# Cross-attention with a ternary MLP: the short last tiles share a stage slot, and the context is loaded in two transfers

### What does this kernel compute?

```python
def xattn(x, y):                       # x: layernormed [16, 256, 128], y: context [16, 1601, 96]
    q = (x @ wq + bq).reshape(B, Sq, H, D).transpose(0, 2, 1, 3)
    k = (y @ wk + bk).reshape(B, -1, H, D).transpose(0, 2, 1, 3)
    v = (y @ wv + bv).reshape(B, -1, H, D).transpose(0, 2, 1, 3)
    attn = softmax(einsum('bhqd,bhkd->bhqk', q, k) / sqrt(D))
    return einsum('bhqk,bhkd->bhqd', attn, v).transpose(0, 2, 1, 3).reshape(B, Sq, E) @ wo + bo

x = x + xattn(layernorm(x), ctx)
# FFN: activations rounded to 8 bits per row, weights to -1, 0, 1 times a scale
x = x + bitlinear(silu(bitlinear(xn, w_gate)) * bitlinear(xn, w_up), w_down)   # xn = layernorm(x)
```

### What was edited?

The column range of 65 keys (k3) and the value tile of 65 keys, which is now step 0 of the values, are made in one stage slot at unit 15: the keys into the first columns of the bank, the values into the columns from 256 on (`SQ`); VectorE takes both and then frees the stage once. The other value steps follow at units 17, 35 and 43, and the second up product goes from unit 43 to 41; the slot at unit 45 is gone. The context comes in two transfers: its first 512 columns, then x, then the remaining 1089 columns. At the start, the spreading of the second key range goes ahead of the load of the second context. On VectorE the order of takes follows the slots, and `scale_h(1)` goes behind the last take of values.

```diff
-V_STEPS = [list(range(t, min(t + 4, TILES))) for t in range(0, TILES, 4)]
+V_STEPS = [[TILES - 1]] + [list(range(t, t + 4)) for t in range(0, TILES - 1, 4)]
...
-STAGE_AT = {"k0": 1, "down": 3, "k1": 5, "out1": 7, "o": 9, "wo": 11, "k2": 13, "k3": 15, "v0": 17, "x": 19,
-            "q": 21, "xq": 23, "gate0": 25, "up0": 29, "bound": 31, "flag": 33, "v1": 35, "gate1": 37,
-            "v2": 41, "up1": 43, "v3": 45, "out0": 49}
+STAGE_AT = {"k0": 1, "down": 3, "k1": 5, "out1": 7, "o": 9, "wo": 11, "k2": 13, "v0_k3": 15, "v1": 17, "x": 19,
+            "q": 21, "xq": 23, "gate0": 25, "up0": 29, "bound": 31, "flag": 33, "v2": 35, "gate1": 37,
+            "up1": 41, "v3": 43, "out0": 49}
...
+        v_stage = [stage[:, SQ:BANK]] + [stage] * (len(V_STEPS) - 1)
...
                 sp.wait_ge(v_made, len(V_STEPS) * n)
-                sp.dma_start(y_t[0:DC, :], ctx_t[n]).then_inc(y_loaded, DMA)
+                sp.dma_start(y_t[0:DC, 0:BANK], ctx_t[n][:, 0:BANK]).then_inc(y_head_loaded, DMA)
                 sp.dma_start(x_in[:, :, :], x_view[n]).then_inc(x_loaded, DMA)
+                sp.dma_start(y_t[0:DC, BANK:SK], ctx_t[n][:, BANK:SK]).then_inc(y_loaded, DMA)
...
+            spread_k(0, 0, 1)
             load(1)
-            spread_k(0, 0, 1)
...
                 elif i == 0:
+                    pe.wait_ge(y_head_loaded, DMA * n)
+                elif i == 1:
                     pe.wait_ge(y_loaded, DMA * n)
...
+                    if prep and u == STAGE_AT["v0_k3"]:
+                        make_k(n, len(CHUNKS) - 1, stage_use(b, "v0_k3"))
+                        make_v(n, 0, None)
...
+                last_range = i == len(CHUNKS) - 1
+                if last_range:
+                    dve.wait_ge(v_made, len(V_STEPS) * n + 1)
...
+                if not last_range:
+                    taken.then_inc(stage_free, 1)
...
                     take_k(n, 3)
+                    take_v(n, other, 0)
...
-                    take_v(n, other, 0)
+                    take_v(n, other, 1)
...
-                    take_v(n, other, 1)
+                    take_v(n, other, 2)
...
                     take_gate(f, 1)
-                if prep:
-                    take_v(n, other, 2)
                     take_up(f, 1)
                     largest_h(1)
-                    scale_h(1)
...
                 if prep:
                     take_v(n, other, 3)
                 if mlp:
+                    scale_h(1)
                     round_h(1)
```

More of the change, by code:

```diff
@@ L242, in build @@
         y_loaded = sem("y_loaded")
+        y_head_loaded = sem("y_head_loaded")
         y_first = [sem(f"y_first{i}") for i in range(len(SPLITS))]
@@ L586, in make_v @@
             def make_v(n, i, use):
-                bank = v_first[i] if is_first(n) else stage
+                bank = v_first[i] if is_first(n) else v_stage[i]
                 if use is not None:
@@ L789, in iteration @@
                     score_unit(b, par, u)
-                    for i in range(len(CHUNKS)):
+                    for i in range(len(CHUNKS) - 1):
                         if prep and u == (FIRST_AT if is_first(b) else STAGE_AT)[f"k{i}"]:
                             make_k(n, i, stage_use(b, f"k{i}"))
-                    for i in range(len(V_STEPS)):
+                    if prep and u == STAGE_AT["v0_k3"]:
+                        make_k(n, len(CHUNKS) - 1, stage_use(b, "v0_k3"))
+                        make_v(n, 0, None)
+                    for i in range(1, len(V_STEPS)):
                         if prep and u == STAGE_AT[f"v{i}"]:
@@ L877, in take_k @@
                 dve.wait_ge(k_made, len(CHUNKS) * n + (i + 1))
+                last_range = i == len(CHUNKS) - 1
+                if last_range:
+                    dve.wait_ge(v_made, len(V_STEPS) * n + 1)
                 dve.tensor_scalar(k32[:, c:c + w], stage[:, 0:w], 1.0, None, ALU.mult, ALU.max,
                                   accum_out=k_ends[:, 0, i:i + 1])
-                dve.tensor_scalar(k_parts[:, TOP, c:c + w], stage[:, 0:w], 1.0, None, ALU.mult, ALU.min,
-                                  accum_out=k_ends[:, 1, i:i + 1]).then_inc(stage_free, 1)
+                taken = dve.tensor_scalar(k_parts[:, TOP, c:c + w], stage[:, 0:w], 1.0, None, ALU.mult, ALU.min,
+                                          accum_out=k_ends[:, 1, i:i + 1])
+                if not last_range:
+                    taken.then_inc(stage_free, 1)
                 dve.drain().then_inc(k_copied, 1)
@@ L936, in take_v @@
                 dve.wait_ge(v_made, len(V_STEPS) * n + (i + 1))
-                for dst, src in v_places(stage, par, i):
+                for dst, src in v_places(v_stage[i], par, i):
                     last = dve.tensor_copy(dst, src)
@@ L1302, in iteration @@
                     take_gate(f, 1)
+                    take_up(f, 1)
+                    largest_h(1)
                 else:
                     ternary_weights()
-                if prep:
-                    take_v(n, other, 2)
[L1307 to L1311, removed]
-                    scale_h(1)
-                else:
                     skip(1)
```

### What does the profiler show before the change?

How to read it: one execution, slowest core, us unless ns; L and a number is a source line. 1 busy time by engine, 2 the same in 40 slices (tenths; PEclk the granted TensorE clock), 3 DMA queues, 4 the chain that set the end, 5 groups by cost and what they waited for, 6 DMA issues and landing times.

```text
span 946.0 us, 20727 instructions
## 1 busy us (share of the span) xinstructions
PE 876.1 (93%) x7866; PEld 318.9 (34%) x7866; DVE 489.7 (52%) x1670; ACT 804.5 (85%) x876; POOL 188.1 (20%) x223
## 2 busy tenths in 40 slices
PE   6699999999999999999999999999999999999982
PEld 5333333333333333333333333333333333333221
DVE  6153654646455465655546565454656555464335
ACT  1399898989989898898999889889998989999980
POOL 2122222111222211222221122222012222201000
PEclk8699999999999999999999999999999999999995
DMA  7977465567655557755556676545767555575000
GB/s 132 176 124 125 87 96 97 99 90 119 109 89 89 99 89 102 111 92 104 92 103 99 102 115 96 97 90 95 109 102 113 91 103 93 94 108 76 2 16 8
DMA packets 99565, 90.66 MB, mean 96 GB/s; under 512 B 25549, under 2 KB 95838, under 8 KB 99418
## 3 DMA queue, kind: packets, MB, share of 16 engines
q1 hardware_dynamic: 81610, 84.73, 53.5%
q10 hardware_dynamic: 16404, 3.97, 3.9%
q0 software_dynamic: 1440, 0.51, 0.5%
HBM read 60.04 MB, written 25.18 MB: 90 GB/s over the span
## 4 chain that ended last, share of the span: by engine, by line
PE 53%; ACT 24%; DMA 12%; issue 7%; DVE 2%; DVEq 1%; ACTq 0%; POOLq 0%; POOL 0%
ACT probs L540 23%; PE acc L692 22%; PE scores L676 13%; DMA y_t<-ctx_t 11%; PE stage L584 6%; PE stage L593 6%; ACT gate_tanh L545 2%; PE stage L761 1%; PE stage L720 1%; PE stage L609 1%; DMA q_rows<-s_scratch 1%; PE stage L705 1%; PE stage L603 1%; PE stage L841 1%; PE stage L744 0%
## 5 line engine op out<-in xcount | busy, mean ns | idle before, releaser
L540 ACT ACTIVATE probs<-scores 128x1024 f32<-128x1024 f32 (+1 forms) x832 | 784.8, 1044 | 95.0 <-PE scores L676 88.9
L692 PE MATMUL acc<-probs,v_ones 128*18 128x512 f32 (+1 forms) x3328 | 443.0, 601 | 0.6 <-issue 0.3
L676 PE MATMUL scores<-q_rows,k_rows 50*128 50x256 bf16 (+1 forms) x3328 | 266.0, 274 | 25.7 <-ACT probs L540 14.4
L676 PEld LDWEIGHTS scores<-q_rows,k_rows 50*128 50x128 bf16 (+1 forms) x3328 | 124.7, 96 | 406.4 <-ACT probs L540 340.1
L469 POOL TENSOR_TENSOR k_rest<-k,k_parts 128x512 f32<-128x512 f32 (+1 forms) x47 | 52.9, 1126 | 313.4 <-DVEq L998 307.9
L448 POOL TENSOR_TENSOR rstd<-var_eps,minus_half 128x2 f32<-128x2 f32 x32 | 22.8, 712 | 362.2 <-DVE var_eps L949 362.2
L692 PEld LDWEIGHTS acc<-probs,v_ones 128*18 128x18 f32 (+1 forms) x3328 | 58.5, 96 | 96.3 <-issue 49.4
L878 DVE TENSOR_SCALAR_CACHE_REDUCE k<-stage 128x512 f32<-128x512 f32 (+1 forms) x60 | 34.4, 573 | 107.7 <-PE stage L584 107.7
L584 PE MATMUL stage<-y_t,kv_sb 97*128 97x512 f32 (+1 forms) x120 | 58.1, 567 | 15.5 <-DMA y_t<-ctx_t 15.4
L938 DVE COPY v_ones<-stage 128x256 f32<-128x256 f32 (+1 forms) x120 | 39.2, 368 | 50.3 <-PE stage L593 50.1
L593 PE MATMUL stage<-kv_sb,y_t 97*128 97x128 f32 (+1 forms) x390 | 58.6, 289 | 0.0
(11 more groups left out here) (131 smaller groups left out, 566.8 us busy)
## 6 DMA issues: line engine op xcount, KB each, us to landing
k_rows<-k_scratch SPq DMA_DIRECT2D x192, 128.0 KB, 4.8
k_rows<-k_scratch SPq DMA_DIRECT2D x96, 144.2 KB, 7.2
k_scratch<-k_parts SPq DMA_DIRECT2D x32, 384.0 KB, 5.5
y_t<-ctx_t SPq DMA_DIRECT2D x15, 600.4 KB, 7.9
k_scratch<-k_parts SPq DMA_DIRECT2D x16, 432.8 KB, 3.2
q_rows<-q_scratch SPq DMA_DIRECT2D x96, 64.0 KB, 2.3
q_scratch<-q_parts SPq DMA_DIRECT2D x16, 192.0 KB, 3.8
x_in<-x SPq DMA_DIRECT2D x16, 128.0 KB, 7.8
```

Of the source, the lines that this page charges most:

```text
L540: act.activation(probs[0:n, probs_slot(par, u), :], scores[0:n, SLOTS[par][u], :], ACT.Exp, scale=SCORE_SCALE).then_inc(exped, 1)
L676: last = pe.matmul(scores[0:KEYS[t], SLOTS[par][u], a * BANK + i * SQ:a * BANK + (i + 1) * SQ], k_rows[rows, par, p, t * P:t * P + KEYS[t] ...
L692: last = pe.matmul(acc[32 * c:32 * c + VW, :], v_ones[0:n, par, t, g * STRIPS + c, :], pair, start=(t == 0), stop=(t == TILES - 1))
```

### What were the times without the change?

| | |
|---|---|
| time, median of 3 runs | 953.52 us (948.62 to 954.66) |
| profiled execution | 947.86 us, span 946.0 us |
| granted TensorE clock, mean | 0.974 of full speed |
| TensorE (PE) busy | 876.1 us, 93% |
| ScalarE (ACT) busy | 804.5 us, 85% |
| VectorE (DVE) busy | 489.7 us, 52% |
| chain that ended last, by engine | PE 53%, ACT 24%, DMA 12%, issue 7% |
| chain, the context's transfer (y_t<-ctx_t) | 11% of the span |
| context: 15 transfers of 600.4 KB (KB of 1024 bytes) | 7.9 us from issue to landing, median |
| key rows: 192 transfers of 128 KB | 4.8 us |
| key scratch: 32 transfers of 384 KB | 5.5 us |

### Did it help?

Faster: a run takes 1.1% less time than it did.

The kernel after takes 942.67 us (median of 6 runs, 938.58 to 943.42), the kernel before beside it 953.65 us (948.62 to 955.01). The ratio is 0.9886, 95% interval 0.9853 to 0.992. The profiled executions stand only 5.1 us apart (942.81 and 947.86 us), since that of before is faster than all of its six timed runs; so the traces are used here for where time goes, and the timed runs for how much.

The account below looks back on a forecast made before the run. The prediction took TensorE to bound the kernel where the change acts, with ScalarE following. From 953.5 us it took off 15.4 us of context waits and added 2 us lost to ScalarE, giving 940 us; it predicted 940.5 us, range 934 to 949.

Parts of the forecast that it names:

- The first key product waits for its context, 15.4 us in all, and the change removes this.: Next batch's first key product on TensorE waits 13 of 15 times, about 1.2 us each; the change removes this.
- The issue should come about 1.3 us sooner: Context load's issue, after its last reader moves from unit 45 to the full value step at 43: about 1.3 us sooner.
- The first transfer should land about 3 us sooner by itself.: Context load: first transfer, 192 of 600 KB, lands about 3 us sooner, estimated from the page's landing times.
- The short tile's 0.4 us moves from unit 45 to unit 15, and both lie on the chain.: TensorE at units 45 and 15: the short tile's 0.4 us only moves, so nothing on TensorE is saved.
- the strongest way to the other side: VectorE's stage chain late, TensorE waits at units 17 to 25, 1.5 us per batch: about 961 us; slower by over 1%: 0.05.
- the additional copy on VectorE costs nothing: VectorE, before the stage is free again: one more copy of about 0.35 us, used two units later, should cost nothing.
- Some of the gained time will be lost where ScalarE becomes the limit, 2 us in all.: Single exponentials on the chain in batches without the wait: 0.1 to 0.2 us lost per batch, 2 us in all.

### Why was the prediction right in the sum and wrong in some of its steps?

**The main cause.** The kernel became 1.1% faster because the context's first 512 columns are a transfer of their own. That change alone took 930.4 us beside 950.2 us for the kernel before (ratio 0.9809, interval 0.9768 to 0.985). The new slots, that is the places among a batch's 52 units of scores where the other products are made (the merged slot at unit 15 and the order behind it), gave part of it back. Alone they made the kernel slightly slower, 952.0 us (ratio 1.0029, interval 1.0005 to 1.0053). With all the rest of the change and the slots of before it took 935.6 us (ratio 0.9839), and the full change 942.7 us (0.9886); these two intervals overlap a little, but the traces show 54.54 us and 55.06 us from one batch's first key product to the next's. The order at the start, changed alone, had no effect (950.8 us, ratio 1.0012, interval 0.9982 to 1.0042).

**"The first key product waits for its context, 15.4 us in all, and the change removes this."** Right. The waits fell to 5.2 us, and where the split stood alone to 2.1 us, with 54.49 us a batch instead of 55.55 us. Over the 12 batches from the third on that is 12.7 us, and the waits in them fell by 11.6 us; most of the rest, 1.4 us, is a fall of the clock behind one of the waits, told below. So the waits were no slack: their end came back in full.

**"The issue should come about 1.3 us sooner", counted as part of the gain.** It came 1.2 us sooner with the slots alone (8.91 us ahead of the key product instead of 7.74 us), and it brought no time: that kernel took 952.0 us (ratio 1.0029), with 14.6 us of waits. This is the first step that failed. A second buffer for the context, with its load issued 3 us sooner, settled why: the load then landed 10.6 us after its issue instead of 7.9 us, and the time stayed (949.98 us, ratio 0.9998). The load stands behind six transfers of 144 KB of key rows, with the DMA engines full for most of the way; from the first issue of these six to the landing of the context it took 14.0 us before, 14.1 us with the new slots alone and 13.8 us with the second buffer.

**"The first transfer should land about 3 us sooner by itself."** The mechanism was right and the size was off: 6.2 us instead of 7.9 us with the split alone, so 1.7 us. The estimate came from the landing times of other transfers, none of which stood behind these six key-row transfers; that this is what made it too large is likely but was not tried. It was mostly enough, since the mean wait was 1.2 us.

**"The short tile's 0.4 us moves from unit 45 to unit 15, and both lie on the chain."** This is the second step that failed, and it hid the cost. The chain of waits ran through both, but ScalarE set the pace at unit 45: from unit 41 to 49 it took 7.93 us with the short product at 45 and 7.92 us without it. At unit 15 TensorE sets the pace, and there the product costs 0.22 us, since part of it lies over the key product in front. The new order also put the 1.1 us value product from unit 41, where TensorE was ahead, to unit 43; with it back at 41 that stretch fell from 8.17 to 7.92 us.

**"The merged slot makes the stage's chain on VectorE late, so that TensorE waits at units 17 to 25 for 1.5 us per batch", the strongest way to the other side.** It did not happen. From the value product at unit 17 to the product at unit 41 it takes 24.62 us with the merged slot and 24.60 us without it. That the additional copy on VectorE costs nothing was right.

**"Some of the gained time will be lost where ScalarE becomes the limit, 2 us in all."** This is the third step that failed: more was lost, and for another reason. With the split alone nothing was lost. The new slots are what costs, 0.52 us a batch in the traces, so about 6 us in the 12 steady batches. By the timed runs, each beside its own kernel before, it is some 4.5 us (ratios 0.9886 and 0.9839), with intervals that overlap. In the traces the full change is also 3.3 us behind at the third batch's first key product, compared with the kernel that has the slots of before (148.63 and 145.29 us). Most of that, 2.4 us, follows from one wait of 3.2 us in the second batch, told below. With the slots alone there was a wait of 6.0 us in the same place, and with the last value step put back to unit 41 one of 0.7 us; what makes it long stays open.

**The sum.** 953.5 - 15.4 + 2 gave 940, and 942.7 was measured, within the range. It came out in part by luck, since errors on both sides met. Of the 15.4 us of waits 5.2 us stayed, and the slots cost more than 2 us. Against that, the split alone gained 19.8 us by the medians; its interval is 14 to 22 us, so that it is worth more than the 15.4 us of waits is not clear of noise. Of the 19.8 us the traces explain 12.7 us in the 12 batches from the third on. Another 5.3 us lies ahead of the very first of these key products, where the landing of the first shift rows (a small load that the first scores need) took between 3.6 and 9.0 us in kernels with the same start, so it can't be put down to the split.

### What carries over to other kernels?

When a load lands late, look at what its queue sends just before and at the DMA engines' share in that stretch: where they were full, as here, an earlier issue and a second buffer only lengthened the landing, and what helped was to send first the bytes that are needed first. A product's place on the chain does not say that it costs time there: where TensorE was ahead of ScalarE, a product of 0.4 us more or less changed 0.01 us, and where TensorE set the pace it cost 0.22 us. Measure the parts of a change one by one, since the best part here was faster alone than the whole.

### What did the runs show of the hardware?

A wait of TensorE can cost more than its length, since its clock may fall behind it. The clearest case is in the second batch. Windows of the kernel after around it: length, busy time of TensorE, weight loads, VectorE, ScalarE and GpSimd, then the granted clock, the DMA share and GB/s.

```profile
86.00:88.70 2.70, 2.70 (x32) 0.72 (x24) 0.36 (x2) 2.70 (x4) 0.00 (x0) 1.00 1.12 118
88.70:91.90 3.20, 0.04 (x2) 0.00 (x0) 0.00 (x0) 2.32 (x3) 0.00 (x0) 0.82 1.10 175
91.90:94.00 2.10, 2.04 (x6) 0.54 (x10) 0.00 (x0) 0.00 (x0) 0.00 (x0) 0.50 0.50 130
94.00:98.20 4.20, 4.20 (x27) 0.80 (x28) 2.21 (x9) 1.75 (x2) 1.40 (x2) 0.58 0.01 3
```

TensorE stood idle for 3.2 us, its granted clock fell from full speed (2.4 GHz) to 0.50 (1.2 GHz), and the key product behind it took 2.08 us instead of 1.12 us:

```profile
91.96 2.08 PE L591 MATMUL stage<-y_t,kv_sb 97*128 97x512 f32 x2 [3.22 <-DMA y_t<-ctx_t]
```

From this product to the next key product it took 6.71 us, and 4.33 us in the kernel with the slots of before, whose wait there was 1.45 us and whose clock stayed at 1.00. So the wait of 3.2 us cost about 2.4 us more. With the slots alone a wait of 6.0 us in the same place did the same (6.63 us, granted clock 0.55). The Trainium skill, in "TensorE: Matmul & The Clock Gate", Part 1, names these two states, busy at 2.4 GHz and idle at 1.2 GHz; the trace agrees.

A shorter wait can do it too, and does not always. In the kernel before, the clock fell behind a wait of 1.68 us, but not behind waits of 1.74 and 1.81 us in other batches. A window behind the wait of 1.68 us, with the key product and the product of exponentials and values (`acc`) behind it:

```profile
318.00:320.00 2.00, 2.00 (x18) 0.53 (x11) 1.67 (x9) 0.42 (x1) 0.00 (x0) 0.50 0.03 8
```

```profile
316.17 1.12 PE L584 MATMUL stage<-y_t,kv_sb 97*128 97x512 f32 x2 [1.68 <-DMA y_t<-ctx_t]
317.22 1.78 PE L692 MATMUL acc<-probs,v_ones 128*18 128x512 f32 x8
```

These eight matmuls take 1.05 us at full speed, and from this key product to the next it took 6.22 us instead of the 4.81 us of nearly all the other batches. So this fall cost 1.4 us. In the kernel with the split alone no wait for the context is longer than 1.2 us, and the clock falls behind none of them.
